# The last block of a hybrid decoder: latent attention by halves of the queries, with its neighbours' work between its steps

### What does this kernel compute?

```python
x = x + _L1_attn_a_ref(_layernorm(x), ...)   # the third attention
x = x + _L1_ffn_ref(_layernorm(x), ...)      # experts with relu, here called f1
x = x + _L1_attn_b_ref(_layernorm(x), ...)   # latent attention
x = x + _L1_ffn_ref(_layernorm(x), ...)      # the same experts again, f2
return x

def _L1_attn_b_ref(x, ...):                  # 16 heads, latent sizes 96 and 64
    qc = rms_norm(x @ wq_down, q_norm_w)
    q_nope, q_pe = qc @ wq_up, qc @ wq_rope
    kvc = rms_norm(x @ wkv_down, kv_norm_w)
    kv = kvc @ wkv_up
    k_nope, v = kv[..., :128], kv[..., 128:]
    k_rope = apply_rope(x @ wk_rope)
    q = concatenate([q_nope, apply_rope(q_pe)])
    k = concatenate([k_nope, k_rope])
    probs = softmax(q @ k.T / sqrt(192) + causal_mask)
    return (probs @ v) @ wo

def _L1_ffn_ref(x, W_up, W_down, W_gate, W_expert):
    logits = x @ W_gate.T
    rw = softmax(top_k(logits, 2))
    return relu(x @ W_up.T) @ W_down.T + sum(rw) * (x @ W_expert)
```

### What was edited?

The latent attention, its projection out, the last norm, the experts and the store become part of the block of the third attention. The attention goes by halves: first all eight pairs for the tiles 0 to 3 (units 0 to 7), then for 4 to 7 (units 8 to 15). Queries are projected two units ahead instead of one pair. The second half's last norm and latents are made between the steps of units 0 to 5 (`TO_LATENTS`), since units 0 to 7 only need the first half's. The first half's out, norm and experts go between the steps of units 8 to 15 (`TO_END`). Bank 7, which the projections use, also serves this work, so that it waits for one user after another. Inverse roots that ScalarE took from a table are made on VectorE by Newton steps. In the last step the projections out of seven of the eight pairs are made ahead, and behind the attention stands only the second half, which is stored by pairs of tiles.

```diff
+class LatentAttend:
...
+    UNITS = 2 * LPAIRS
+    AHEAD = 2
+    FIRST_BANKS = (0, 1, 2)
...
+        self.steps = [(m, t) for m in range(self.UNITS) for t in range(HT * (m // LPAIRS), HT * (m // LPAIRS) + HT)]
...
+    def part_at(self, m, t):
+        if m + self.AHEAD >= self.UNITS or t % self.HT == self.HT - 1:
+            return None
+        return m + self.AHEAD, t % self.HT
+    def part_bank(self, m, part):
+        return self.core.bank[self.FIRST_BANKS[part]] if m == 0 else self.proj
...
+    def rest(self, pe, m, t, between):
+        for g in range(1, len(self.groups[t])):
+            for a in range(2):
+                self.transposes(pe, m, t, g, a)
+        if t % self.HT == self.HT - 1:
+            self.inverse(pe, m)
+        between()
+        for g in range(len(self.groups[t])):
+            self.values(pe, m, t, g)
+    def tensor(self, pe, before_part, between, behind, last):
+        former = None
+        for m, t in self.steps:
+            def middle():
+                if self.part_at(m, t):
+                    before_part(*self.part_at(m, t))
+                    self.project(pe, *self.part_at(m, t))
+                between(m, t)
+            self.score(pe, m, t, 0)
+            if former:
                 for a in range(2):
...
+                    self.transposes(pe, *former, 0, a)
+            self.score(pe, m, t, 1)
+            if former:
+                self.rest(pe, *former, middle)
+            else:
+                middle()
+            behind(m, t)
+            former = m, t
+        for a in range(2):
+            self.transposes(pe, *former, 0, a)
+        self.rest(pe, *former, last)
...
+class LatentOut:
...
+    def clear(self, pe, bank):
+        core = self.core
+        core.nc.tensor.matmul(core.bank[bank][:], core.ident_h[:], core.zero_h[:], start=True, stop=False, skip_group_check=True)
+    def project(self, pe, t, bank, pairs, cleared=False):
+        nc, core = self.core.nc, self.core
+        pe.wait_ge(self.attend.ctx_copied, LPAIRS * (t // 4) + pairs[-1] + 1)
+        for c in pairs:
+            last = nc.tensor.matmul(core.bank[bank][:, t % 2 * D:(t % 2 + 1) * D], self.attend.ctxT[t // 4][:, c, t % 4 * P:(t % 4 + 1) * P],
+                                    self.latent.wvo[:, c, :], start=(c == 0 and not cleared), stop=(c == LPAIRS - 1),
+                                    skip_group_check=True)
+        if pairs[-1] == LPAIRS - 1:
+            last.then_inc(self.projected, 1)
...
+    SPARE = (1, 3)
+    DOWN = ((0, 1), (1, 3))
+    TURNS = ((0, 1, 2), (1, 3, 1))
+    SIDE = 7
+    TO_LATENTS = {"spread": (0, 2), "invert": (0, 3), "scale0": (1, 0), "scale1": (1, 1), "turn": (1, 3), "store": (1, 3),
+                  "project": (2, 1), "copy": (2, 1), "square": (2, 2), "means": (2, 3), "root": (3, 0), "weigh0": (3, 1),
+                  "weigh1": (3, 2), "turn2": (4, 1), "high2": (4, 1), "low2": (4, 2), "last": (5, 1)}
+    TO_END = {"out0": 8, "out1": 8, "out2": 9, "out3": 9, "norm": 10, "turn0": 11, "turn1": 11, "logits": 12,
+              "up0": 12, "up1": 13, "ex0": 13, "ex1": 14, "share0": 14}
+    LAST_BANKS = {"out": (7, 0), "turn": (2, 3), "route": (4, 5, 6, 1), "up": (2, 3), "share": (0, 7)}
...
+        norm.turn(pe, 1, 0, (0, 1))
+        folded.turn(pe, 0)
         pe.wait_ge(attend.ctx_stored, 8)
         out.turn(pe, 0, 1, (4, 5), attend.ctxs)
...
         norm.wait_stored(pe, 1, 0)
...
         for n in range(2):
             down.project(pe, 0, n, self.DOWN[0][n])
+        pe.wait_ge(ffn.added[0], 4)
+        fill(2)
+        out.project(pe, 0, 4, (4, 5), c.wo)
         fill(1)
+        out.project(pe, 0, 6, (4, 5), c.wo)
+        fill(1)
+        down.turn(pe, 0, self.TURNS[0])
+        fill(3)
+        down.wait_made(pe, 0)
+        folded.wait_folded(pe, 0)
+        folded.wait_rope(pe)
+        for n in range(3):
+            latents.project(pe, 0, n)
+        fill(2)
         norm.turn(pe, 0, 1, (4, 5))
         fill(1)
         norm.wait_stored(pe, 0, 1)
+        ffn.up(pe, 1, 0, 4)
+        ffn.up(pe, 1, 1, 5)
+        pe.wait_ge(latents.lat_copied, 2)
+        pe.wait_ge(latents.roped, 2)
+        fill(1)
+        pe.wait_ge(folded.low_made, 8)
+        latents.project(pe, 1, 0)
+        for t in range(4, 7):
+            ffn.route(pe, t, self.ROUTED[t])
+            fill(1)
+        latents.project(pe, 1, 1)
+        pe.wait_ge(ffn.relued[1], 1)
+        ffn.route(pe, 7, self.ROUTED[7])
+        fill(1)
+        latents.project(pe, 1, 2)
+        ffn.share(pe, 2, self.SHARED[2])
+        fill(1)
+        pe.wait_ge(ffn.added_r, 5)
+        ffn.share(pe, 3, self.SHARED[3])
+        folded.wait_folded(pe, HEADS // 2 - 1)
+        pe.wait_ge(ffn.added_r, 7)
+        pe.wait_ge(ffn.added[1], 4)
+        def before_part(m, part):
+            if (m, part) == (LPAIRS, 0):
+                down.wait_made(pe, 1)
+            if part == 0:
+                if m - 3 == to_end["out1"]:
+                    pe.wait_ge(latent_out.added[0], 1)
+                if m - 3 == to_end["out3"]:
+                    pe.wait_ge(latent_out.added[0], 2)
+                if m - 3 == to_end["turn1"]:
+                    pe.wait_ge(norm.copied[1], norm.place(2, 0) + 1)
+                if m - 3 == to_end["up0"]:
+                    pe.wait_ge(ffn2.relued[0], 1)
+                if m - 3 == to_end["ex0"]:
+                    pe.wait_ge(ffn2.added_r, 2)
+        def last_step_of(m):
+            return (m, 4 * (m // LPAIRS) + 3)
+        def between(m, t):
+            if m >= LPAIRS and (m, t) == last_step_of(m):
+                pe.wait_ge(latents.roped, 2 * min(m + latents.AHEAD + 1, latents.UNITS))
+            if (m, t) == last_step_of(to_end["out0"]):
+                latent_out.project(pe, 0, side, range(LPAIRS))
+            if (m, t) == last_step_of(to_end["out2"]):
+                latent_out.project(pe, 2, side, range(LPAIRS))
+            if (m, t) == last_step_of(to_end["turn0"]):
+                norm.turn_part(pe, 2, 0, 0, side)
+            if (m, t) == last_step_of(to_end["logits"]):
+                norm.wait_stored(pe, 2, 0)
+                ffn2.logits(pe, 0, side)
+            if (m, t) == last_step_of(to_end["up1"]):
+                ffn2.up(pe, 0, 1, side)
+            if (m, t) == last_step_of(to_end["ex1"]):
+                ffn2.ex(pe, 1, side)
+        def behind(m, t):
+            if (m, t) == to_latents["turn"]:
+                norm.turn(pe, 1, 1, self.SPARE)
+            if (m, t) == to_latents["project"]:
+                norm.wait_stored(pe, 1, 1)
+                for n in range(2):
+                    down.project(pe, 1, n, self.DOWN[1][n])
+            if (m, t) == to_latents["turn2"]:
+                down.wait_latents(pe, 1)
+                for n in range(2):
+                    down.turn_piece(pe, 1, n, self.TURNS[1][n])
+            if (m, t) == to_latents["last"]:
+                pe.wait_ge(down.low_made, 4)
+                down.turn_piece(pe, 1, 2, self.TURNS[1][2])
+            if (m, t) == last_step_of(to_end["out1"]):
+                latent_out.project(pe, 1, side, range(LPAIRS))
+            if (m, t) == last_step_of(to_end["out3"]):
+                latent_out.project(pe, 3, side, range(LPAIRS))
+            if (m, t) == last_step_of(to_end["turn1"]):
+                pe.wait_ge(norm.copied[0], norm.place(2, 0) + 1)
+                norm.turn_part(pe, 2, 0, 1, side)
+            if (m, t) == last_step_of(to_end["up0"]):
+                pe.wait_ge(ffn2.sorted_, 4)
+                ffn2.up(pe, 0, 0, side)
+            if (m, t) == last_step_of(to_end["ex0"]):
+                pe.wait_ge(ffn2.relued[0], 2)
+                ffn2.ex(pe, 0, side)
+            if (m, t) == last_step_of(to_end["share0"]):
+                pe.wait_ge(ffn2.added_r, 4)
+                ffn2.share(pe, 0, side)
+            if (m, t) == (latents.UNITS - 1, 4):
+                pe.wait_ge(ffn2.added[0], 2)
+                ffn2.share(pe, 1, side)
+            if (m, t) == (latents.UNITS - 1, 5):
+                pe.wait_ge(ffn2.added[0], 4)
+                latent_out.clear(pe, side)
+                latent_out.project(pe, 4, side, range(LPAIRS - 1), True)
+            if (m, t) == (latents.UNITS - 1, 6):
+                latent_out.project(pe, 5, side, range(LPAIRS - 1), True)
+        banks = self.LAST_BANKS
+        def last():
+            latent_out.clear(pe, banks["out"][1])
+            for t in (6, 7):
+                latent_out.project(pe, t, banks["out"][1], range(LPAIRS - 1), True)
+        latents.tensor(pe, before_part, between, behind, last)
         for t in range(4, 8):
...
+            latent_out.project(pe, t, banks["out"][t // 2 - 2], range(LPAIRS - 1, LPAIRS), True)
+        norm.turn(pe, 2, 1, banks["turn"])
+        norm.wait_stored(pe, 2, 1)
+        for t in range(4, 8):
+            ffn2.route(pe, t, banks["route"][t - 4])
         for m in range(2):
...
+            ffn2.up(pe, 1, m, banks["up"][m])
```

(181 more changed lines are left out.)

933 lines of the change are left out of this document (439 added, 494 removed).

### What did one profiled run look like?

The page is one execution under the profiler, slowest core; times in us unless marked ns, Lnnn a source line. Parts: engine busy times, 40 slices in busy tenths (PEclk is TensorE's granted clock), DMA queues, the critical chain, the costliest instruction groups (busy, mean ns, idle before and its releaser), DMA issues. The chain is left out here.

```text
span 1984.2 us, 30249 instructions
## 1 busy us (share of the span) xinstructions
PE 1830.7 (92%) x10564; PEld 1259.1 (63%) x10571; DVE 1069.4 (54%) x1785; ACT 919.3 (46%) x1947; POOL 698.9 (35%) x629
## 2 busy tenths in 40 slices
PE   6999899999998998999999996899979599999997
PEld 3333688888886555788888873333336377777785
DVE  6875444444445654444444456888754255555533
ACT  3676433333334665333333334487743245555521
POOL 5100366666663202566666643300010323232200
PEclk8999999999999999999999999899998599999997
DMA  4300444444430401544444422930010000000000
GB/s 125 89 1 1 126 111 109 110 107 110 108 91 23 114 2 43 136 109 108 108 109 110 110 58 66 135 77 1 1 22 0 0 1 2 1 1 1 1 1 22
DMA packets 136919, 121.71 MB, mean 61 GB/s; under 512 B 84305, under 2 KB 122665, under 8 KB 136585
## 3 DMA queue, kind: packets, MB, share of 16 engines
q1 hardware_dynamic: 136809, 120.24, 24.5%
HBM read 111.41 MB, written 8.65 MB: 61 GB/s over the span
## 5 line engine op out<-in xcount | busy, mean ns | idle before, releaser
L1369 DVE TENSOR_TENSOR e_inner_lo<-e_inner,e_inner_hi 128x512 fp32r<-128x512 f32 x192 | 247.4, 1289 | 390.7 <-ACT e_inner_hi L1338 390.5
L1357 POOL TENSOR_TENSOR e_wsilu<-e_silu,e_rw 128x512 f32<-128x512 f32 x192 | 261.5, 1362 | 225.8 <-ACT e_silu L1332 164.0
L1308 PE MATMUL psum<-e_x_hi,e_w_hi 128*128 128x512 f32 x768 | 304.1, 396 | 7.7 <-DVE e_inner L1377 7.7
L1308 PE MATMUL psum<-e_x_hi,e_w_lo 128*128 128x512 f32 x768 | 299.8, 390 | 0.0
L1308 PE MATMUL psum<-e_x_lo,e_w_hi 128*128 128x512 f32 x768 | 299.5, 390 | 0.0
L1332 ACT ACTIVATE e_silu<-psum 128x512 f32<-128x512 f32 x192 | 114.7, 597 | 346.5 <-PE psum L1308 346.5
L1364 POOL TENSOR_TENSOR e_w_lo<-e_raw,e_w_hi 128x384 fp32r<-128x384 f32 x180 | 221.1, 1228 | 129.1 <-ACT e_w_hi L1345 115.9
L1308 PEld LDWEIGHTS psum<-e_x_hi,e_w_hi 128*128 128x128 f32 x768 | 144.4, 188 | 49.1 <-DVE e_inner L1377 16.9
L1064 DVE TENSOR_REDUCE c_mx<-psum 128x1 f32<-128x1024 f32 x128 | 150.6, 1219 | 28.1 <-PE psum L933 27.6
L1308 PEld LDWEIGHTS psum<-e_x_hi,e_w_lo 128*128 128x128 f32 x768 | 144.6, 188 | 30.8
L1308 PEld LDWEIGHTS psum<-e_x_lo,e_w_hi 128*128 128x128 f32 x768 | 144.7, 188 | 29.1
(11 more groups left out here) (366 smaller groups left out, 3262.4 us busy)
## 6 DMA issues: line engine op xcount, KB each, us to landing
e_rw<-e_rw_dram SPq DMA_DIRECT2D x60, 384.0 KB, 5.0
e_rw<-e_rw_dram SPq DMA_DIRECT2D x60, 256.0 KB, 5.3
e_raw<-in_L_ffn_w_gate SPq DMA_DIRECT2D x64, 192.0 KB, 2.6
e_raw<-in_L_ffn_w_up SPq DMA_DIRECT2D x64, 192.0 KB, 2.5
e_raw<-in_L_ffn_w_down SPq DMA_DIRECT2D x32, 384.0 KB, 3.5
e_rw<-e_rw_dram SPq DMA_DIRECT2D x68, 128.0 KB, 4.8
c_parts_dram<-c_part SPq DMA_DIRECT2D x8, 384.0 KB, 2.5
a_qs<-a_parts_dram SPq DMA_DIRECT2D x42, 64.0 KB, 2.3
```

Of the source, the lines that this page charges most:

```text
L1308: last = nc.tensor.matmul(bank[u % 2][:], self.w[a][s][:, KC * which + k, j * P:(j + 1) * P], self.x[b][:, k, h * HALF:(h + 1) * HALF], st ...
L1357: self.core.nc.gpsimd.tensor_tensor(self.wsilu[:, u % 2, :], self.silu[:, u % 2, :], self.rw[s][:, j, h * HALF:(h + 1) * HALF], ALU.mult). ...
L1369: self.core.nc.vector.tensor_tensor(self.inner_parts[1][:, u % 3, :], self.inner[:, u % 2, :], self.inner_parts[0][:, u % 3, :], ALU.subtr ...
```

### How long did it take before?

| what | value |
|---|---|
| time, median of 3 runs | 1986.26 us (1985.53 to 1986.53) |
| the profiled execution | 1985.94 us, span 1984.2 us |
| TensorE busy | 1830.7 us, 92% of the span |
| VectorE, ScalarE, GpSimd busy | 1069.4, 919.3, 698.9 us |
| mean granted TensorE clock | 0.964 of full speed |

### Did it help?

The kernel now needs 1.1% less time.

The changed kernel takes 1963.33 us (median of 4 runs, 1962.03 to 1965.67) against 1985.89 us for the kernel before; the ratio is 0.9888, with a 95% interval of 0.9877 to 0.9900. It is faster by 22.6 us. The profiled execution took 1965.67 us, its span is 1963.9 us, and the mean granted clock rose from 0.964 to 0.973.

What follows compares the result with a forecast made beforehand. TensorE bounds the latent attention, with two stretches around it that it does not fill. Front 34, exchange 5, added matmuls -8, idle time filled 5, delays -10: 26 us saved, 1960 us, range 1942 to 1978 us.

Steps and rivals of the forecast that it cites:

- The front: From 1470 to about 1594 us, ahead of the latent attention: 90 us instead of 124, 34 us saved.
- the exchange between end and attention: Around the attention's end: 45.5 us leave from behind it and 40 us enter it, 5 us saved.
- more matmuls inside: In the latent attention: the second half's norm and latents add 8 us.
- The end: Behind the latent attention, from 1908.7 to 1984.2 us: about 30 us instead of 75.5.
- The idle time inside: In the attention: TensorE's idle 3 to 4% absorbs about 5 us; delayed maxima and late bank 7 lose 10 us.
- The way in which it could have been slower: Forty insertions each stall the attention over 1 us, folds keep the front at 115 us: 1992 us; slower 0.06.

### Why the forecast of 1960 us held, and which of its terms did not

The main cause of the measured gain of 22.6 us (1985.89 to 1963.33 us): most of TensorE's idle and slow time around the latent attention is gone, above all ahead of it. I call the stretch from the third attention's last contexts to the latent attention's first scores the front, and what follows the latent attention's last context the end; the attention is what lies between. The front went from 90.6 to 51.5 us and the end from 75.5 to 28.0 us, 86.6 us together, while the attention in which most of that work now stands grew by 66.3 us.

The forecast was 3 us off the measured time, and part of that closeness is luck. It gave 26 us: 34 us in the front, 5 us from the exchange between end and attention, 8 us lost to more matmuls inside, and 5 us net lost to idle time. By the two profiles the gain is 20.3 us: the front gave 5 us more than forecast and the end 2 us more, and the attention cost 13 us more, 66.3 us instead of 53 us. Of these 13 us, 10 us are idle time.

- **The front was the gain, and its mechanism was right.** The forecast said that 10 us of the second half's work leave, that the first queries' chain is hidden, and that the same matmuls run at a higher clock: 34 us. Measured are 39.1 us. I had taken the stretch as 124 us from 1470 us on, with part of the attention's start in it; from the last contexts to the first scores it is 90.6 us. In it TensorE's idle time fell from 21.0 to 3.2 us, which gives 17.8 us, and its busy time from 69.6 to 48.3 us. Of those 21.3 us, three groups of matmuls of the second half (2.0, 3.3 and 2.8 us in the trace before) left for the attention, and one group of 1.9 us moved to an idle place just before the front. The remaining 11 us are the same matmuls at a granted clock of 0.97 instead of 0.73. Two runs isolate the parts. With the second half's norm and latents made ahead of the attention in one piece, the front grew by 21.9 us, the attention shrank by 7.0 us, and the kernel was 17 us slower than the changed one. With the first queries projected behind everything else again, the front grew by 9.3 us, the attention by 7.5 us, and the kernel was 18 us slower. Undoing either move alone loses most of the 22.6 us; the two losses sum to more than the gain, so they can't be added up as shares of it.

- **The end was sized right, and the attention was not charged enough for it.** The forecast said that 45.5 us leave the end and 40 us enter the attention, a gain of 5 us. 47.5 us left. What entered is 48.5 us, measured with this work put back behind the attention: 40.5 us in which TensorE is busy, one wait of 5.7 us behind the first half's norm chain, and smaller ones. So the exchange paid nothing. It was in fact a loss against a better baseline that I did not consider: with the same work in the same block but behind the attention, the end is 58.1 us instead of 28.0, the attention 48.5 us shorter, and the kernel about 15 us faster (1950.0 us). The end of 75.5 us, with its parts one after another, had 14.5 us of idle time and a clock of 0.87. One block in which the halves overlap, with stores of two tiles that land in 2.2 us instead of one of 6.2 us, already takes 17.4 us off it, at a clock of 0.99. Weaving the first half into an attention in which TensorE is idle only 3 to 6% of the time takes from the end the very work that would hide the second half's norm, and then the second half's routing takes 6.70 us at a granted clock of 0.56 instead of 3.80 us at 1.00. In the two profiles attention and end together differ by 18.4 us, of which 12.2 us are idle time of TensorE and 6.2 us busy time.

- **The idle time inside was the term that failed.** The forecast let the woven work fill 5 us of TensorE's idle time in the attention and lose 10 us where vector work delays a maximum or a matmul bank (bank 7, which the projections share with the woven work) is handed over late: 5 us lost net. The idle time grew by 15.4 us, from 18.1 to 33.5 us. The causes that I named were there: two Newton chains on VectorE ahead of a maximum held TensorE for 3.9 and 5.7 us, and the waits of the woven work for bank 7 were 2.0 us. What I had not charged is VectorE's copy that widens the inverse sums. It is 0.43 us long where GpSimd rests, and lasted up to 2.44 us under GpSimd's subtraction of 2.36 us; the 16 transposes behind these copies waited 21.2 us instead of 10.2 us (the 3.9 us are among them). With ScalarE making the copies (0.62 us each) and little else changed, these waits are 9.3 us, the attention's idle time 21.6 us and its busy time 7.9 us shorter, and the kernel took 1946.8 us, about 20 us less. In the kernel before, the copies began later in the subtraction and lasted 1.18 us at the most, and the same edit gave 9.7 us. So about 10 us of this loss came with the new order, and the rest was there already. Another difference agrees: with the end's work behind the attention again, and less the 7.0 us that the second half's latents take in it, the attention is still 10.9 us longer than before.

- **The way in which it could have been slower** supposed that each of some forty insertions stalls by over 1 us and that the folding of the weights, with one bank for its transposes, keeps the stretch of 124 us at 115 us. It then gave 1992 us, which does not follow from its own terms: 9 us in place of 34 us and 40 us in place of 10 us make about 2015 us. Neither happened. The waits that the profile names in the attention are 32 us in all, 21.2 us of them at the 16 inverse transposes, and moving the second half's insertions out changed these by 0.7 us. In the changed front the folds wait 0.3 us in all, where they waited 9.4 us before; the transposes of a head are issued ahead of the fold before it.

A rival explanation of the idle time was the order itself: the short units of the first half, back to back, would be bound by their own chain of scores, maxima and exponentials. The run with ScalarE refutes it. In the unchanged order TensorE was idle 5% in the first 135.6 us of the attention instead of 13% in the first 150.6 us, at a clock of 0.99 instead of 0.94. What stays open: how far the 6.2 us of busy time between the two places of the end are the clock, what the order by halves and the projection two units ahead cost or gave by themselves (every run derived from the changed kernel has both), and whether the gains of the two faster kernels, 15 and 20 us, add up; they were not combined.

### What carries over to other kernels?

Before work is woven into a stage that already fills its engine, ask what it hides where it stands now. An end whose halves overlap in one block may be better than an end that is shorter but bare: here it was worth about 15 us. Where an engine starts its next long stretch from a serial chain, put the first link of that chain between earlier work (projecting the first queries last again cost 18 us here). And when a reordering puts VectorE's SBUF-to-SBUF instructions at the same time as a long GpSimd instruction, look at their longest duration, not the mean; another engine may do the copy slower and still earlier (0.62 us on ScalarE against 0.43 to 2.44 us on VectorE).

### What did the runs show of the hardware that I had not expected?

Not only VectorE's large copies in SBUF last longer beside GpSimd's work; tiny instructions do as well. In one unit of the second half the Newton steps of the last norm, on 128x4 values, met GpSimd's work. The timeline of the changed kernel:

```profile
1759.22 1.12 DVE L252 SCALAR_TENSOR_TENSOR n_sq<-n_inv 128x4 f32<-128x4 f32 x1
...
1761.52 2.35 POOL L2100 TENSOR_TENSOR l_q_lo<-l_q_whole,l_q_hi 128x1024 fp32r<-128x1024 f32 x1
1761.69 2.20 DVE L254 TENSOR_TENSOR n_fix<-n_sq,n_var 128x4 f32<-128x4 f32 x1
1763.93 0.16 DVE L256 SCALAR_TENSOR_TENSOR n_inv<-n_fix,n_inv 128x4 f32<-128x4 f32 x1
...
1767.88 1.54 PE L1956 MATMUL psum<-ident,l_probs 128*128 128x128 f32 x6 [5.73 <-DVE l_probsT L2043]
```

An instruction that lasts 0.16 us where GpSimd rests lasted 2.20 us, and the chain in which it stands held TensorE for 5.73 us. VectorE's copies and maxima that read PSUM, where matmuls leave their results, kept their durations (0.68 us for the copy of 128x512, 0.69 us at the most, and 1.22 us for the maximum of 128x1024, 1.23 us at the most, with GpSimd busy or not).
